# A four-layer graph network on one core: own rows, offsets and head weights of the edge pass rearranged

## The chip, the core and the metric

The kernel runs on one core of one Trainium2 chip. The metric is the device time of one execution in microseconds (us). Three executions of the kernel before took 2118.34 to 2124.54 us, with a median of 2122.25 us.

## The reference

3125 nodes with 256 features pass through four sublayers; in front of each stands a layer norm with ReLU, and its output is added to `x`. The 53125 edges are sorted by destination and contain a loop for each node. Cut to what matters here:

```python
x = x + h * sigmoid(node_vec1 * relu(coff[:, 0:1]) + relu(coff[:, 1:2]))    # L0, coff: attention over edges
x = x + relu(segment_sum(norm * (bn(h) @ W)[src], dst) + bias)              # L1, graph convolution with loops
# L2: only the first n edges; alpha has one row per edge, 4 heads
xt = (h @ W).reshape(n, 4, 64)
alpha = softmax(leaky_relu(a_l[row] + a_r[col], 0.01), axis=1)              # over the heads
x = x + broadcast(einsum('nh,nhd->nd', alpha[:n], xt[col[:n]]))             # the same for all heads
# L3: attention over the edges, and once more over own loops with the mean edge attributes
x_l, x_r = h @ W_l.T + b_l, h @ W_r.T + b_r
s = leaky_relu(x_l[src] + x_r[dst] + e_attr @ W_e.T, 0.2)                   # 256 columns, 4 heads of 64
alpha = softmax over the edges of a dst of einsum('ehc,hc->eh', s, att)
x = x + h3 + silu(segment_sum(alpha[..., None] * x_l[src], dst) + bias)     # h3: the normed input of L3
```

## The kernel before, in words

**Tiles.** Nodes lie in 25 tiles of 128 partitions. The sorted edges are cut into pieces of at most 128 edges that fall into one node tile; there are 440 of them, called items. For each item a one-hot matrix turns "row of an edge" into "row of a node" on TensorE. Everything is one program in which each engine has its own list of instructions, and waits on semaphores are written by hand; nothing reorders them. The program is a row of blocks (stages), and in a block each engine runs its own loop.

**Stages that the change touches**, in their order in time:

- The *GCN pass* (layer 1) goes over the 440 items: POOL gathers the edges' rows (L1181), PE multiplies them by a one-hot matrix (L1233) and DVE adds the product to the sums `acc` of the node tile (L1262). DVE clears `acc` before.
- The *layer-2 projection* loads the weights of layer 2, multiplies the attention vectors into them (four small matmuls, "the fold"), adds each node's own row to `acc` (POOL, L1310, `add_self`), forms the mean attributes `loop_attr`, and then runs each of the 25 tiles through a pipeline: DVE scales, adds and takes moments (L1360), ACT takes the root and writes the normed rows, PE turns and multiplies them, ACT copies the product, SP stores it.
- The *layer-2 update* gathers two tables' rows (POOL) in five groups of five node tiles. For a group DVE forms the logits (L1490), ACT the exponentials, DVE the shares, the weighted mean of heads, and the addition to `x`. This block also loads and folds the weights of layer 3 and spreads the biases to all partitions (`bias_rows`).
- The *layer-3 projection* is a pipeline over the 25 tiles again: `norm_tiles` on DVE, `norm_rows` on ACT (root L468, rows L476), turn and two products of 260 columns on PE (L497), DVE adds the biases and writes `h` (left product) and `xl_linear`, and the right product is split into three bf16 parts `xr_parts` (ACT L1547, DVE and POOL the differences).
- The *edge pass* (layer 3) is the largest block. It runs in steps; step `s` begins the pair of items 2s and 2s+1. Two steps make a quad (four items) and ten a group (20 items, five quads). The loops of the engines say at which step offset a piece of work stands: `for q in quads_at(s, 17): weigh(q)` is the weighing of quad q, 17 steps after its first step. There are 220 pair steps, and the 13 pairs of node tiles ("own pairs", for the loops with mean attributes) stand in steps 0 to 13.
- The *final stage* divides, applies SiLU and writes the output.

**One quad in the edge pass.** PE's `far` and ACT's `place` (L1926) make a place matrix for four items. PE's `sums` adds up in PSUM, for each of two items, three bf16 matmuls with `xr_parts` (L1821), the attributes (L1824) and the gathered row through an identity matrix (L1826, in f32). ACT's `bend` (L1938, L1939) writes the positive part to `soft`, DVE multiplies by the attention vector (`scale_soft`, L2027) and reduces to logits (`reduce_soft`, L2038). Once per group follow the maxima along the edges (`mask`, `scans`, `states`, `top`), a turn on PE, the exponentials on ACT (L1964, L1965) and `deposit`. Then DVE multiplies the gathered rows by the shares of the four heads (`weigh`, L2127), ACT copies the shares beside them (`beside`, L1974), PE makes the one-hot matrix with ACT (`near`, `make_onehots` L1932) and multiplies (`collect`, L1885), and DVE adds the product to `acc` (L2141).

**Names in the trace.** The ring of 44 gathered rows, `slots`, shows as `arena`; `soft`, `weighted`, `masks` and `terms` as `x`; `shares3`, `run` and `tops` as `wbuf`. `banks` is PSUM. PE may collect an item only when its one-hot matrix, its weighed rows and its shares are there:

```python
def collect(t):
    pe.wait_ge(onehots3, t // 4 + 1)
    pe.wait_ge(weighed3, t // 4 + 1)
    pe.wait_ge(beside3, t // 4 + 1)
    if t >= 2:
        pe.wait_ge(added3, t - 1)
```

## Time and profile before

| | profiled execution before |
|---|---|
| device time | 2118.02 us |
| span from first to last instruction | 2116.2 us |
| mean granted TensorE clock | 0.794 |
| PE (TensorE) busy | 1539.7 us, 73% |
| PEld (weight loads, beside PE) | 983.9 us, 46% |
| DVE (VectorE) busy | 1477.8 us, 70% |
| ACT (ScalarE) busy | 575.6 us, 27% |
| POOL (GpSimd) busy | 1137.7 us, 54% |
| DMA | 225.76 MB, mean 107 GB/s |

The busy shares are averages over all stages, which have different limits; what an edit is worth is read from its own stage. Busy time of PE is counted per matmul as modelled by the profiler, and the clock granted to TensorE is given as a share of full speed. The profile calls a wait by what ended it: `[1.94 <-PE banks L1826]` is 1.94 us of idle time, ended by PE writing `banks` in line 1826. The GCN pass ran from about 389 to 947 us, the layer-2 projection to 1011, the update to 1091, the layer-3 projection to 1160, the edge pass to 2042, and the final stage to the end.

### The profile page before, as it was taken

How to read it: one execution, taken by the hardware profiler on the slowest of the kernel's cores; microseconds unless marked ns; L12 is line 12 of the kernel's file. 1: busy time of each engine (PE TensorE's matmuls, PEld its weight loads, DVE VectorE, ACT ScalarE, POOL GpSimd, SP SyncE). 2: the span in 40 equal slices, each digit the busy share in tenths (PEclk: the TensorE clock that was granted, in tenths of full speed). 3: DMA queues.
4: the chain of work that ended last, by engine and by line, in shares of the span. 5: the costliest groups of instructions: out<-in, count | busy, mean ns of one | idle time of the engine just before them, and what ended most of it. 6: DMA issues, size and time to landing. Idle time of an engine off the chain costs nothing. (4 is left out here: it accounts for less than half of the span.)

```text
span 2116.2 us, 37047 instructions
## 1 busy us (share of the span) xinstructions
PE 1539.7 (73%) x8751; PEld 983.9 (46%) x8751; DVE 1477.8 (70%) x3627; ACT 575.6 (27%) x1486; POOL 1137.7 (54%) x1287
## 2 busy tenths in 40 slices
PE   0755467667766776776137799999999999999850
PEld 0644355333333333334025466666666666666520
DVE  4788788655555555548368347888878887888779
ACT  0422165200000000006026124333333333333323
POOL 3255200477777777772633515666656666666234
PEclk8555557777777767758569799999999999999965
DMA  5577401455555555442232413333433333333121
GB/s 123 169 190 190 117 6 38 124 153 136 144 144 146 137 144 153 131 119 61 69 101 59 100 37 88 99 105 98 106 95 104 99 102 101 104 99 99 50 72 55
DMA packets 267261, 225.76 MB, mean 107 GB/s; under 512 B 166167, under 2 KB 232786, under 8 KB 266217
## 3 DMA queue, kind: packets, MB, share of 16 engines
q0 software_dynamic: 45328, 123.85, 21.2%
q1 hardware_dynamic: 205961, 82.96, 15.8%
q10 hardware_dynamic: 15808, 17.04, 2.4%
q8 instruction: 69, 1.13, 0.2%
q14 instruction: 95, 0.78, 0.1%
HBM read 188.15 MB, written 35.49 MB: 106 GB/s over the span
## 5 line engine op out<-in xcount | busy, mean ns | idle before, releaser
L1714 POOL DMA_INDIRECT arena<-l_table,src_idx x440 | 484.6, 1101 | 338.4 <-PE banks L1826 116.3
L1181 POOL DMA_INDIRECT arena<-gcn_table,src_idx x440 | 418.8, 952 | 287.9 <-POOLq L1061 154.2
L1233 PE MATMUL banks<-arena,onehot 128*128 128x272 f32 x880 | 395.3, 573 | 164.7 <-issue 56.5
L1233 PEld LDWEIGHTS banks<-arena,onehot 128*128 128x128 f32 x880 | 192.5, 258 | 367.1 <-DVE onehot L1243 172.4
L1262 DVE TENSOR_TENSOR acc<-acc,banks 128x272 f32 x440 | 192.6, 438 | 236.5 <-PE banks L1233 232.8
L1885 PE MATMUL banks<-x,onehot 128*128 128x264 f32 x880 | 268.5, 425 | 28.2 <-ACT onehot L1932 18.7
L1938 ACT ACTIVATE x<-banks 128x512 f32<-128x512 f32 x233 | 138.8, 596 | 497.1 <-PE banks L1826 474.8
L1826 PE MATMUL banks<-arena,ident 128*128 128x260 f32 x880 | 271.8, 391 | 0.0
L2141 DVE TENSOR_TENSOR acc<-acc,banks 128x264 f32 x440 | 187.3, 426 | 71.6 <-DVE acc L2141 45.7
L1821 PE MATMUL banks<-xr_parts,place_ring 128*128 x1320 | 228.9, 281 | 5.3 <-ACT place_ring L1926 3.2
L1885 PEld LDWEIGHTS banks<-x,onehot 128*128 128x128 f32 x880 | 149.3, 194 | 94.4 <-issue 46.8
L2027 DVE TENSOR_TENSOR x<-x,tile_col 128x1040 f32<-128x1040 f32 (+1 forms) x123 | 144.4, 1176 | 64.2 <-ACT x L1939 64.0
L1821 PEld LDWEIGHTS banks<-xr_parts,place_ring 128*128 128x128 bf16 x1320 | 126.6, 99 | 97.1 <-issue 41.1
L1208 ACT CAST xr_parts<-xr_parts 128x512 bf16<-128x512 f32 x26 | 16.1, 618 | 492.8 <-DVE xr_parts L1248 492.8
L1826 PEld LDWEIGHTS banks<-arena,ident 128*128 128x128 f32 x880 | 136.0, 194 | 7.3
L1243 DVE TENSOR_SCALAR onehot<-iota_b,place_cols 128x128 f32<-128x128 bf16 x440 | 132.6, 302 | 9.5 <-PEq L1061 4.1
L830 PE MATMUL banks<-node_parts,place_ring 128*128 128x50 bf16 x1320 | 86.1, 215 | 68.9 <-DVE place_ring L858 66.4
L2038 DVE TENSOR_REDUCE wbuf<-x 128x16 f32<-128x1040 f32 x110 | 135.4, 1231 | 0.1
L497 PE MATMUL banks<-wbuf,arena 128*128 128x260 f32 (+3 forms) x500 | 131.0, 391 | 5.9 <-DVE arena L503 3.6
L2127 DVE TENSOR_TENSOR x<-arena,wbuf 128x1024 f32<-128x1024 f32 x110 | 134.0, 1218 | 0.0
L1824 PE MATMUL banks<-we_parts,place_ring 128*128 128x260 bf16 x440 | 122.3, 278 | 0.0
L497 PEld LDWEIGHTS banks<-wbuf,arena 128*128 128x128 f32 x500 | 96.8, 224 | 25.0 <-DVE arena L503 8.5
(359 smaller groups left out, 2202.7 us busy)
## 6 DMA issues: line engine op xcount, KB each, us to landing
acc<-src_rows_d SPq DMA_DIRECT2D x110, 128.0 KB, 3.7
acc<-dst_rows_d SPq DMA_DIRECT2D x110, 128.0 KB, 4.1
place_ring<-attr_parts_d SPq DMA_DIRECT2D x440, 32.0 KB
attr_parts_d<-xr_parts ACTq DMA_DIRECT2D x26, 384.0 KB, 3.4
arena<-gcn_table,src_idx POOLq DMA_INDIRECT x440, 2.8
arena<-l_table,src_idx POOLq DMA_INDIRECT x440, 2.9
arena<-edge_attr_d SPq DMA_DIRECT2D x110, 32.0 KB
x<-terms_d SPq DMA_DIRECT2D x220, 5.0 KB
```

The source lines that it names most:

```text
L497: ins = pe.matmul(bank[2 + slot * len(groups) + b][:, 0:hi - lo], ht_ring[:, slot, k, :], wbuf[:, k, lo:hi], start=(k == 0), stop=(k == CH ...
L1181: pool.indirect_dma_start(g_ring[:, t % RING, 0:FEAT], None, gcn_table, bass.IndirectOffsetOnAxis(ap=src_idx[:, t:t + 1], axis=0)).then_in ...
L1233: pe.matmul(bank[u % ACC_BANKS][:, 0:GCN_COLS], onehot[:, u, :], g_ring[:, u, :], start=True, stop=True).then_inc(summed1, 1)
L1262: dve.tensor_tensor(into, into, bank[t % ACC_BANKS][:, 0:GCN_COLS], ALU.add).then_inc(added1, 1)
L1714: pool.indirect_dma_start(slots[:, t % SLOTS, :], None, l3_table, bass.IndirectOffsetOnAxis(ap=src_idx[:, t:t + 1], axis=0)).then_inc(rows ...
L1821: pe.matmul(into, places, xr_parts[:, bass.ds(tiles[q][t % 4], 1), k, :].rearrange("p a f -> p (a f)"), start=(k == 0), stop=False)
L1826: ins = pe.matmul(into, ident[:], slots[:, t % SLOTS, :], start=False, stop=True)
L1885: pe.matmul(bank[6 + t % 2][:, 0:OUT_COLS], onehot[:, t % 8, :], weighted[:, t % 8, :], start=True, stop=True).then_inc(collected3, 1)
L1938: act.activation(into[:, :, :, 0:HEAD_DIM], sums[:, :, 0:FEAT].rearrange("p i (h d) -> p i h d", h=HEADS), ACT.Relu)
L2027: return dve.tensor_tensor(rows, rows, att_cols.unsqueeze(1).broadcast_to([P, n, L3_COLS]), ALU.mult)
L2038: dve.tensor_reduce(edge_logits[:, g % 2, :, 4 * k:4 * k + 4].rearrange("p h i -> p i h"), soft[:, q % 2, :, :].rearrange("p i (h d) -> p ...
L2141: dve.tensor_tensor(into, into, bank[6 + t % 2][:, 0:OUT_COLS], ALU.add).then_inc(added3, 1)
```

## The change

**Before the edge pass.** The loads and the fold of layer 2 move from the layer-2 projection into the GCN pass (`spread_heads`, `FOLD_AT`). The own rows are put into `acc` by one ACT copy at the start of that pass; this takes the place of DVE's clearing of these columns and of POOL's `add_self`. `loop_attr` is formed at the end of the layer-2 projection. The layer-2 update and the layer-3 projection, two blocks before, become one block: DVE's `update` of five tiles stands in front of the moments of its first tile, ACT's exponentials of the next group stand in front of a tile's root, ACT instead of DVE writes the left product to `h` and `xl_linear` and copies the turned tile, its bias is added by PE with a matmul of one contraction row, and the last difference of the three parts moves from POOL to DVE. Preparations of the edge pass (patterns, `we_parts`, constants) move into this block too.

**In the edge pass.** In odd steps PE's identity matmul of the gathered row is dropped, for both items; DVE adds the two gathered rows to the two PSUM banks instead (`fill`), and ACT bends after that. DVE weighs heads 0 and 1 (`DVE_HEADS = 2`); heads 2 and 3 are weighed by ACT, in `beside`, with eight `activation` calls of 64 columns whose scale is a column of `shares3`. A gather may write to its slot only when `beside` is done as well. The offsets of weighing, collecting and adding grow by one step, and DVE's adds no longer stand side by side. Of the 13 own pairs eight stand in the lead-in, in every second step, and five behind the last pair step. The numbers of the node tiles are loaded 20 items at a time instead of four.

```diff
+DVE_HEADS = 2
...
+                for dst, name in ((wbuf[:, :, 0:FEAT], "l2_w"), (wt2, "l2_wt"), (attn2[:], "l2_attn")):
+                    sp.dma_start(dst, io[name]).then_inc(l2_loads, 16)
+                sp.dma_start(row_b[:], io["l1_bias"].broadcast_to([P, FEAT])).then_inc(l2_loads, 16)
                 for c in range(EDGE_CHUNKS):
                     slot = c % 2
...
+                act.copy(acc[:, :, 0:FEAT], h[:]).then_inc(own_rows_in, 1)
...
                     u = t % RING
+                    if t == FOLD_AT:
...
+                c.link(dve.memset(acc[:, :, FEAT:GCN_COLS], 0.0))
+                c.link(dve.tensor_scalar(small[0][:], degree1[:], -1.0, 1.0, ALU.add, ALU.max))
+                c.link(dve.reciprocal(small[0][:], small[0][:]))
+                dve.wait_ge(own_rows_in, 1)
                 for t in range(ITEMS):
...
+                    if t == FOLD_AT // 2:
+                        spread_heads()
+                    if t == FOLD_AT + RING:
+                        dve.wait_ge(folded, 1)
+                        c.link(dve.tensor_copy(wbuf[:, :, FEAT:L2_COLS], bank[6][:, 0:16].rearrange("p (k n) -> p k n", k=CHUNKS)))
...
-                def add_self(t, slot, rnd):
-                    rows = acc[:, bass.ds(t, 1), 0:FEAT].rearrange("p a f -> p (a f)")
-                    pool.tensor_tensor(rows, rows, h[:, bass.ds(t, 1), :].rearrange("p a f -> p (a f)"), ALU.add
-                                       ).then_inc(self_added, 1)
-                tile_loop(pool, NODE_TILES, 5, add_self)
...
+                        pe.matmul(left, ht_ring[:, slot, k, :], wbuf[:, k, 0:L3_COLS], start=(k == 0), stop=False)
+                    pe.matmul(left, ones[0:1, :], bias3[0:1, 0:L3_COLS], start=False, stop=True).then_inc(s3.projected, 1)
...
+                def exps(k):
                     ts = slice(k * G2, (k + 1) * G2)
                     act.wait_ge(less2, k + 1)
                     act.activation(alpha[:, ts, :], alpha[:, ts, :], ACT.Exp).then_inc(exp2, 1)
+
+                def next_exps(t, slot, rnd):
+                    if t % G2 == G2 - 1 and t + 1 < NODE_TILES:
+                        exps((t + 1) // G2)
...
+                exps(0)
+                pipelined(act, [(0, next_exps), (0, root), (LAG_SCALE, rows), (LAG_SCALE + 1, turned_copy), (LAG_SCALE + 2, left)]
...
+                def update(k):
...
+                    dve.tensor_tensor(tile_x, tile_x, mean_head.unsqueeze(2).broadcast_to(all_heads), ALU.add).then_inc(x3_done, G2)
+
+                def updates(t, slot, rnd):
+                    if t % G2 == 0:
+                        update(t // G2)
...
+                norm_tiles(dve, s3, [(updates, (x3_done, 0))], None, None,
+                           later=[(1 + LAG_SCALE + 3, right), (1 + LAG_SCALE + 4, rest), (1 + LAG_SCALE + 5, last)])
...
+        def own_at(s, offset):
+
+            first, rest = divmod(s - offset, 2)
+            if rest == 0 and 0 <= first < OWN_FIRST:
+                return [first]
+            o, rest = divmod(s - offset - PAIR_STEPS, 2)
+            return [o + OWN_FIRST] if rest == 0 and 0 <= o < OWN_PAIRS - OWN_FIRST else []
...
-                        pe.matmul(into, attrs_turned[:, t // 4 % 2, t % 4, :], we_parts[:], start=False, stop=False)
-                        pe.wait_ge(rows3_in[t % (SLOTS // 2)], 16 * (t // (SLOTS // 2) + 1))
-                        ins = pe.matmul(into, ident[:], slots[:, t % SLOTS, :], start=False, stop=True)
+                        ins = pe.matmul(into, attrs_turned[:, t // 4 % 2, t % 4, :], we_parts[:], start=False, stop=s % 2 == 1)
+                        if s % 2 == 0:
+                            pe.wait_ge(rows3_in[t % (SLOTS // 2)], 16 * (t // (SLOTS // 2) + 1))
+                            ins = pe.matmul(into, ident[:], slots[:, t % SLOTS, :], start=False, stop=True)
...
-                    for q in quads_at(s, 16):
+                    for q in quads_at(s, 17):
                         near(q)
-                    for q in quads_at(s, 18):
+                    for q in quads_at(s, 19):
                         collect(4 * q)
                         collect(4 * q + 1)
-                    for q in quads_at(s, 19):
+                    for q in quads_at(s, 20):
                         collect(4 * q + 2)
                         collect(4 * q + 3)
-                    for g in groups_at(s, 11):
...
                     if q >= 2:
                         act.wait_ge(collected3, 4 * q - 4)
+                    for j in range(4):
+                        t = 4 * q + j
+                        for hd in range(DVE_HEADS, HEADS):
+                            d = slice(hd * HEAD_DIM, (hd + 1) * HEAD_DIM)
+                            act.activation(weighted[:, t % 8, d], slots[:, t % SLOTS, d], ACT.Identity,
+                                           scale=shares3[:, g % 2, 4 * k + j, hd:hd + 1])
                     act.copy(weighted[:, q % 2 * 4:q % 2 * 4 + 4, FEAT:OUT_COLS], shares3[:, g % 2, 4 * k:4 * k + 4, :]).then_inc(beside3, 1)
...
+                def fill(s):
+
+                    dve.wait_ge(summed3, s + 1)
+                    for t in (2 * s, 2 * s + 1):
+                        dve.wait_ge(rows3_in[t % (SLOTS // 2)], 16 * (t // (SLOTS // 2) + 1))
+                    at = 2 * s % SLOTS
+                    sums = banks[:, 2:4, 0:L3_COLS]
+                    dve.tensor_tensor(sums, sums, slots[:, at:at + 2, :], ALU.add).then_inc(filled3, 1)
...
+                    cols = DVE_HEADS * HEAD_DIM
+                    dve.tensor_tensor(weighted[:, q % 2 * 4:q % 2 * 4 + 4, 0:cols].rearrange("p i (h d) -> p i h d", h=DVE_HEADS),
+                                      slots[:, at:at + 4, 0:cols].rearrange("p i (h d) -> p i h d", h=DVE_HEADS),
+                                      shares3[:, g % 2, 4 * k:4 * k + 4, 0:DVE_HEADS].unsqueeze(3).broadcast_to([P, 4, DVE_HEADS, HEAD_DIM]),
                                       ALU.mult).then_inc(weighed3, 1)
...
 
                 for s in range(LAST_STEP + 1):
+                    for q in quads_at(s, 20):
+                        add(4 * q)
+                    for q in quads_at(s, 21):
+                        add(4 * q + 2)
+                    if s % 2 == 1 and s < PAIR_STEPS:
+                        fill(s)
                     for q in quads_at(s, 2):
                         scale_soft(q)
...
+                    for o in own_at(s, 4):
+                        own_scale(o)
+                        own_dot(o)
```

The first place is **ACT in two steps of the edge pass**. Before, in the order in which ACT issues them (`place_ring` is written by `place`, `x` from `banks` by `bend`, `x` from `wbuf` by `beside`, `onehot` by `make_onehots`):

```order
L1938 ACTIVATE x<-banks 128x8x64
L1939 COPY x<-banks 128x8
L1926 ACTIVATE place_ring<-banks,ones 128x512
L1974 COPY x<-wbuf 128x4x8
L1938 ACTIVATE x<-banks 128x8x64
L1939 COPY x<-banks 128x8
L1932 ACTIVATE onehot<-banks,ones 128x512
```

And the same two steps of the changed kernel:

```order
L2022 ACTIVATE x<-banks 128x8x64
L2023 COPY x<-banks 128x8
L2010 ACTIVATE place_ring<-banks,ones 128x512
L2069 ACTIVATE x<-arena,wbuf 128x64 x8
L2071 COPY x<-wbuf 128x4x8
L2022 ACTIVATE x<-banks 128x8x64
L2023 COPY x<-banks 128x8
L2016 ACTIVATE onehot<-banks,ones 128x512
```

Eight multiplies of 64 columns have come in between the even step's `place` and the copy of the shares, and the odd step's `bend` now stands behind them.

The second place is **PE in the second item of the step in which `near` stands**, an even step before and an odd one now. Before (the last of the three matmuls of L1821 with its register instruction, then the attributes, the gathered row, and `near` and `collect` of earlier quads):

```order
L1821 ISA
L1821 MATMUL banks<-xr_parts,place_ring 128x260
L1824 MATMUL banks<-we_parts,place_ring 128x260
L1826 MATMUL banks<-arena,ident 128x260
L1806 MATMUL banks<-a,x 128x128 x4
L1885 MATMUL banks<-x,onehot 128x264 x2
```

And changed:

```order
L1905 ISA
L1905 MATMUL banks<-xr_parts,place_ring 128x260
L1908 MATMUL banks<-we_parts,place_ring 128x260
L1890 MATMUL banks<-a,x 128x128 x4
L1973 MATMUL banks<-x,onehot 128x264 x2
```

The identity matmul of the gathered row is gone from the odd step, from both of its items; in even steps it still stands behind the attributes (now L1911). Before, it stood in every step.

The third place is **ACT in the layer-3 projection** (`small` is the root of a tile's variance, `arena` from `x` the normed rows, `xr_parts` the three bf16 parts). Before, for one tile and the begin of the next:

```order
L468 ACTIVATE small<-moments,eps_col 128x1
L476 ACTIVATE arena<-x,shift,rstd 128x256
L1547 CAST xr_parts<-arena 128x260 x3
L468 ACTIVATE small<-moments,eps_col 128x1
L476 ACTIVATE arena<-x,shift,rstd 128x256
```

And changed, for one tile and the start of the one after it where a new group of five begins (`tile_col` holds the logits of layer 2, `h` and `xl_linear` the left product, `arena` from `banks` the turned tile):

```order
L1549 ACTIVATE small<-moments,eps_col 128x1
L1555 ACTIVATE arena<-x,shift,rstd 128x256
L1569 COPY arena<-banks 128x256
L1561 COPY h<-banks 128x256
L1562 COPY xl_linear<-banks 128x4
L1567 CAST xr_parts<-arena 128x260 x3
L1541 ACT_TABLE_LOAD
L1541 ACTIVATE tile_col<-tile_col 128x20
L1549 ACT_TABLE_LOAD
L1549 ACTIVATE small<-moments,eps_col 128x1
```

ACT has three copies more per tile, and in four places the exponentials of the next group, with a table load ahead of them and one behind, stand in front of a tile's root.

## Rows read from the trace of the kernel before

**Rows 1.** Stages: us, busy us (instructions) of PE, PEld, DVE, ACT, POOL; TensorE clock share, DMA.
```profile
1091.00:1160.00 69.00, 56.62 (x250) 43.80 (x250) 57.74 (x229) 44.70 (x126) 18.04 (x28) 0.95 0.32 97
1280.00:1990.00 710.00, 689.20 (x3943) 450.68 (x3942) 579.49 (x1056) 267.10 (x739) 440.83 (x395) 0.99 0.38 100
1990.00:2042.00 52.00, 41.97 (x156) 23.56 (x154) 37.17 (x79) 9.48 (x26) 0.00 (x0) 0.77 0.01 1
```
**Rows 2.** Timeline of PE, edge pass: start us, us, line, op, tiles [idle before].
```profile
1601.12 1.16 PE L1885 MATMUL banks<-x,onehot 128*128 128x264 f32 x4
1602.12 0.50 PE L1821 MATMUL banks<-xr_parts,place_ring 128*128 x3
1602.56 0.60 PE L1826 MATMUL banks<-arena,ident 128*128 128x260 f32 x2
1603.00 0.50 PE L1821 MATMUL banks<-xr_parts,place_ring 128*128 x3
...
1608.71 0.50 PE L1821 MATMUL banks<-xr_parts,place_ring 128*128 x3
```
**Rows 3.** Timeline of ACT in the same microseconds of the edge pass.
```profile
1604.09 0.60 ACT L1938 ACTIVATE x<-banks 128x512 f32<-128x512 f32 x1 [1.94 <-PE banks L1826]
...
1604.62 0.70 ACT L1926 ACTIVATE place_ring<-banks,ones 128x512 bf16<-128x512 f32 x1
1605.20 0.23 ACT L1974 COPY x<-wbuf 128x32 f32<-128x32 f32 x1
```
**Rows 4.** Groups of DVE by line and shape: busy us, mean ns | idle before.
```profile
L2127 DVE TENSOR_TENSOR x<-arena,wbuf 128x1024 f32<-128x1024 f32 x110 | 134.0, 1218 | 0.0
L2027 DVE TENSOR_TENSOR x<-x,tile_col 128x520 f32<-128x520 f32 x12 | 8.4, 698 | 30.3 <-ACT x L1939 30.3
```
**Rows 5.** Timeline of ACT: small instructions with operands read from SBUF pointers.
```profile
971.42 0.30 ACT L468 ACTIVATE small<-moments,eps_col 128x1 f32<-128x1 f32 x1
971.62 0.59 ACT L476 ACTIVATE arena<-x,shift,rstd 128x256 f32<-128x256 f32 x1
...
1631.09 0.26 ACT L1964 ACTIVATE factor<-banks,hi_col 128x4 f32<-128x4 f32 x1 [0.77 <-PE banks L1877]
1631.25 0.31 ACT L1965 ACTIVATE wbuf<-banks 128x80 f32<-128x80 f32 x1
```
**Rows 6.** Timeline of POOL and DVE in the layer-2 projection.
```profile
947.22 18.46 POOL L1310 TENSOR_TENSOR acc<-acc,h  x24 [5.08 <-POOLq L1175]
...
957.37 1.57 DVE L1360 SCALAR_TENSOR_TENSOR acc<-acc,dinv,row_b 128x256 f32<-128x256 f32 x2 [0.16 <-DVE loop_attr L1354]
...
969.23 0.45 DVE L1360 SCALAR_TENSOR_TENSOR acc<-acc,dinv,row_b 128x256 f32<-128x256 f32 x1
```
**Rows 7.** Timeline of DVE, ACT and PE: layer-2 update, start of the layer-3 projection.
```profile
1029.95 0.17 DVE L1490 TENSOR_TENSOR tile_col<-tile_col,acc 128x20 f32<-128x20 f32 x1
...
1042.42 0.18 DVE L1490 TENSOR_TENSOR tile_col<-tile_col,acc 128x20 f32<-128x20 f32 x1 [5.34 <-DMA acc<-l_table,idx]
...
1091.13 1.28 ACT L468 ACT_TABLE_LOAD   x1 [6.57 <-PEq L1402]
...
1095.47 3.18 PE L497 MATMUL banks<-wbuf,arena 128*128 128x260 f32 x8
```
**Rows 8.** Timeline of PE: begin, lead-in and end of the edge pass.
```profile
1170.88 0.59 PE L1834 MATMUL banks<-ident,loop_attr 128*16 128x128 f32 x2 [8.03 <-DMA we_parts<-acc]
...
1187.20 0.50 PE L1844 MATMUL banks<-xr_parts,ident_b 128*128 128x260 bf16 x3
...
1190.67 0.38 PE L1834 MATMUL banks<-ident,loop_attr 128*16 128x128 f32 x2
...
1277.47 0.53 PE L1821 MATMUL banks<-xr_parts,place_ring 128*128 x3 [1.40 <-ACT place_ring L1926]
...
1995.13 0.60 PE L1826 MATMUL banks<-arena,ident 128*128 128x260 f32 x2
```

More of the change, by code:

```diff
@@ L1224, in _, with fold @@
             def _(pe):
+                def fold():
+                    pe.wait_ge(heads_ready, 1)
+                    pe.wait_ge(l2_loads, 64)
+                    for k in range(CHUNKS):
+                        for f in range(CHUNKS):
+                            ins = pe.matmul(bank[6][:, k * 8:k * 8 + 2 * HEADS], wt2[:, f, k * P:(k + 1) * P],
+                                            heads_of[:, f, :], start=(f == 0), stop=(f == CHUNKS - 1))
+                    ins.then_inc(folded, 1)
                 for t in range(ITEMS):
                     u = t % RING
+                    if t == FOLD_AT:
+                        fold()
                     if u % CHUNK == 0:
@@ L1450, in _ @@
+                pipelined(pe, [(0, turn), (1, multiply)])
             @block.scalar
             def _(act):
-                for k in range(GROUPS2):
+                def exps(k):
                     ts = slice(k * G2, (k + 1) * G2)
@@ L1582, in less, with rest @@
+                    dve.tensor_tensor(right_ring[:, slot, :], bank[3 + slot * 2][:, 0:L3_COLS], bias_right, ALU.add).then_inc(right_ready, 1)
+                def rest(t, slot, rnd):
                     dve.wait_ge(parts_made[0], t + 1)
```

542 lines of the change are left out of this document (276 added, 266 removed).

## The prediction

> **What bounds the kernel now.** I read the busy time by stage first, then timelines of single engines. Three quarters of what the change touches is the last big loop, the edge pass. There PE works 689.20 of 710 us at 0.99 of full clock, DVE 579.49 and ACT only 267.10 [rows 1]: PE is the bound, DVE stands close behind, ACT has room. The steps from 18 on run from 1277.47 to 1995.13 us [rows 8], 202 steps in 717.7 us, so 3.553 us a step and 35.5 us for a group of ten steps (five quads). A quad without group work takes 1602.12 to 1608.71 = 6.59 us [rows 2]; the group's own work adds 35.5 - 5 x 6.59 = 2.6 us. The projections before it are different: DVE (57.74 of 69 us) and PE (56.62) share the work [rows 1], and in the update DVE waits 5.34 us for each group of gathered rows [rows 7]. A faster PE is therefore worth something in the edge pass alone.
>
> **The pass: what PE loses.** An item takes PE 0.88 us (1602.12 to 1603.00), and its identity matmul, the gathered row, 0.44 us of that (1602.56 to 1603.00) [rows 2]. In odd steps both items of a pair lose it: 0.88 us a quad, 4.4 us a group. PE's floor is 35.5 x 689.20 / 710 - 4.4 = 30.1 us a group.
>
> **What DVE gets.** No row shows DVE adding two banks and writing them back to PSUM. The nearest, 128x520 in SBUF, took 698 ns [rows 4]; I take 0.70 for `fill` (bounds 0.6 and 1.2, the second being a 128x1024 multiply). `weigh` shrinks from 1.218 us [rows 4] to two heads, 0.70 by the same row. So five quads gain 5 x 0.70 and lose 5 x 0.52; from 35.5 x 579.49 / 710 = 29.0 DVE comes to 29.9 us a group. Its adds no longer stand in pairs that wait for each other. DVE and PE thus stand level at about 30, if nothing else binds.
>
> **What ACT gets, and what I take to bind.** `beside` gains eight multiplies of 64 columns with a scale read from a pointer. No row has this shape. A one-column instruction with one pointer lets the next start 0.20 us later (971.42 to 971.62) and one of four columns 0.16 (1631.09 to 1631.25) [rows 5]; 64 columns add some 0.05, since 512 let the next start 0.58 later (1604.62 to 1605.20) [rows 3]. So 0.21 to 0.25 us apiece; I take 0.25, since that row works from SBUF to SBUF as these do. Upper end: 0.40, the 0.59 of a 256-column instruction with two pointers [rows 5], less 192 columns, with no overlap at all. `beside` then lasts 8 x 0.25 + 0.23 = 2.23 us instead of 0.23 [rows 3].
>
> The Trainium skill ("ScalarE: Activation LUTs", Rules for kernel authors) says to give plain multiplies to VectorE, not ScalarE. By that rule the edit is a loss: DVE saves 0.52 us a quad and ACT pays 2.0. The idle time of ACT in this stage speaks against the rule as long as ACT's work is not in a loop with PE's; but it is.
>
> For PE may not collect a quad before `beside` has weighed it, and `beside` stands on ACT behind the even step's `bend` and `place`. That loop runs: even `sums` starts (1602.12), ACT starts to bend 1.97 us later (1604.09), reaches `beside` 1.11 us after that (1605.20) [rows 3], works 2.23, PE collects two items in 1.00 (1601.12 to 1602.12) [rows 2], and the next even `sums` starts. T = 1.97 + 1.11 + 2.23 + 1.00 = 6.31 us a quad. PE's odd `sums`, `near` and two other collects lie inside the wait. On the collects' far side some of the group's own work stays (carry, turn back, a longer load of tile numbers): I take 1.7 of the 2.6. So 5 x 6.31 + 1.7 = 33.25 us a group, 3.325 a step: **202 x (3.553 - 3.325) = 46 us**. With 0.21 apiece T is 5.99 and the gain 78; at DVE's and PE's floor (30.5 with some jitter) it is 102.
> What is late next is the gather: its slot is now free only after `beside` too. Four steps still lie between the release and the row's use, about 12.6 us; I cost it at nothing.
>
> **Lead-in.** Before, PE waited 8.03 us for `we_parts` and the first sums came after 1170.88 [rows 8]; those loads now lie in the stage before, so the pass starts **8 us** earlier. Steps 0 to 17 then took 106.6 us (to 1277.47) with 13 own pairs. An own pair is 3.47 us of PE (1187.20 to 1190.67) [rows 8]. After, two steps cost 2 x 0.88 + 2 x 0.44 for items, 0.4 for `far`, 3.7 for a pair and its turn, 6.7 together; eight such are 54, two steps without a pair 3, the group's first work and a slow clock at the start 8: 65. **41 us** less (30 to 48).
>
> **Tail.** Five pairs, 18 us of PE, meet a tail in which PE worked 41.97 of 52 us at 0.77 of the clock [rows 1]. Ten us hide in the idle time, and there is one step more: **9 us** lost (4 to 18).
>
> **Layer-2 projection.** The block began near 947.22, and DVE's first useful scaling was at 957.37 [rows 6], 10.2 us later. The fold that lay between is now done inside the GCN pass, where DVE and PE have pauses for a dozen short instructions. POOL's 24 adds lasted 18.46 us, and while they ran DVE needed 0.78 us for what later took 0.45 [rows 6]: some 3.5 us more. The end of the block hangs on stores and ACT as well, so **12 us** (8 to 15). If the ACT copy of the own rows came late, the GCN pass would lose those us at its start; it replaces a clearing of the same array by DVE.
>
> **The merged update and projection.** Taken apart, they ran from 1029.95 [rows 7] to about 1160 [rows 1], 130 us. Merging looks like hiding 69 us, but the rows say less. An update is 7.13 us of DVE (1042.42 - 5.34 - 1029.95) [rows 7]. ACT's exponentials for group k + 1 stand ahead of the root of tile 5k + 4, and that tile's variance stands behind the update on DVE. So rows, turns and products of the next tiles are queued behind the update: PE runs dry for about 6 us in each of four updates (7.13, plus 1.3 for a table load of 1.28 [rows 7], less what PE still has). Then it restarts at the lower clock: the first eight matmul records took 3.18 us [rows 7], against 8 x 0.22 at the full clock [rows 2]; 2 us lost each time. PE's tile is 56.62 / 25 = 2.26 us [rows 1], and with a bias matmul of 0.44 about 2.6. Sum: 3 for preparations moved here, 7 for the first update, 65, 4 x 8, and 12 to fill and drain (69 - 56.6 before): 120. **10 us** gained.
>
> **The sum** is 12 + 10 + 8 + 41 + 46 - 9 = 108 us, against the profiled execution's 2118.0: 2010. The median of the runs lies 4.2 above that execution, so 2014.
>
> **The rivals.**
> *The floor is reached.* If the eight multiplies overlap more deeply than 0.21, PE and DVE bind at 30.5 a group: 102 instead of 46, time 1958. For it: 0.16 between two instructions in one row; against it: that one read PSUM. Chance 0.20.
> *The merged stage pays.* If PE stays at the lower clock for all 25 tiles, as after the idle stretch before 1095.47, each tile costs 2.6 more; less what I have charged, 56 us: 2070. For it: PE now works in bursts; against it: it came back to 0.95 in the projection of before [rows 1]. Less of it, or table loads wholly in line, gives 2035 to 2070. Chance 0.22.
> The Trainium skill ("ScalarE: Activation LUTs", Table sets: the hidden batching unit) says to batch ACT calls by table set, and this stage alternates Exp and Sqrt five times. By the page's 2.66 us a switch ten switches are 27 us, against 5 in my sum: an estimate of 2036. The trace shows the 1.28 of one load, begun before its operand was ready.
> *ACT becomes the bound outright.* If the multiplies do not overlap, 0.40 each, `beside` lasts 3.43, T is 7.51, a group 39.25 and a step 3.925: 75 us lost instead of 46 won, 2118 - 62 + 75 + 4 = 2135, slower. It decides from 0.384 us apiece on, where T is 7.38 and eats the other 62 us. Against it: every pair of ACT rows overlaps. Chance 0.05.
> *Much smaller gain.* A stall that I don't see (gathers late, the tail longer) leaves 2080 to 2128: 0.05.
>
> **How the numbers follow.** My own case has 0.48 and by itself 1985 to 2035. The floor's case and the merged stage's each hold about 0.2, so the range takes in most of both, 1945 to 2075. About 0.3% (6 us) is what a measurement can tell from no change. Faster 0.92, the same 0.03, slower 0.05.
>
> **What would show it.** Right: PE's waits in the pass end on ACT's weighing line, about 0.7 us a quad; eight multiplies start 0.25 apart; a group takes 33 us; the merged stage shows PE gaps of 6 us at each update; sums start 8 us sooner. Wrong: PE without waits and a group at 31 or below; multiplies 0.35 and more apart; a merged stage that ends before 25 tiles x 2.6 allow, or a PE at half clock throughout; gathers named in PE's or DVE's waits.

## The result and the profile after

The changed kernel takes 2059.25 us (median of 4 runs, 2058.22 to 2060.97) against 2121.97 us before: a ratio of 0.9706, 95% interval 0.9690 to 0.9723. That is 63 us less, where 108 were forecast. The two profiled executions differ by 57 us in span (2116.2 and 2059.2), and every stage below is accounted for in these.

The stages after, by the view of windows (lead-in, steady steps, tail with the final stage); columns as in [rows 1]:

```profile
1151.80:1222.20 70.40, 62.85 (x363) 40.76 (x364) 40.24 (x53) 23.98 (x68) 41.12 (x41) 0.94 0.40 105
1222.20:1929.20 707.00, 609.08 (x3575) 401.42 (x3576) 577.42 (x1161) 453.65 (x1548) 427.96 (x396) 0.98 0.38 101
1929.20:2059.00 129.80, 49.00 (x228) 29.21 (x226) 104.43 (x220) 56.02 (x171) 39.94 (x50) 0.69 0.16 52
```

In the steady steps PE is now busy for 86% of the time instead of 97% [rows 1], so the matmuls did go; but the stretch is hardly shorter. The borders themselves are single rows of the timelines of DVE and PE: the first scaling in the layer-2 projection, the first update, the first sums of the edge pass, those of step 18, and the last matmul of step 219.

```profile
953.15 0.88 DVE L1356 SCALAR_TENSOR_TENSOR acc<-acc,dinv,row_b 128x256 f32<-128x256 f32 x2 [0.42 <-PEq L1185]
...
1024.10 0.18 DVE L1627 TENSOR_TENSOR tile_col<-tile_col,acc 128x20 f32<-128x20 f32 x1 [0.22 <-DVE hi_col L1618]
...
1151.86 0.83 PE L1905 MATMUL banks<-xr_parts,place_ring 128*128 x3 [1.10 <-ACT place_ring L2010]
...
1222.29 0.50 PE L1905 MATMUL banks<-xr_parts,place_ring 128*128 x3
...
1929.97 0.27 PE L1908 MATMUL banks<-we_parts,place_ring 128*128 128x260 bf16 x1
```

Against the borders before [rows 6 to 8] this is the account. Before, the pass is taken to begin with its first turn (1170.88), 0.7 us ahead of its first sums; counted from those, the second row would gain 0.7 us more and the third 0.7 less.

| stretch | before, us | after, us | difference | forecast |
|---|---|---|---|---|
| up to the first update | 1029.95 | 1024.10 | -5.9 | -12 |
| first update to the pass | 140.9 | 127.8 | -13.2 | -10 - 8 |
| lead-in, steps 0 to 17 | 106.6 | 70.4 | -36.2 | -41 |
| steps 18 to 219 | 717.7 | 707.7 | -10.0 | -46 |
| tail and final stage | 121.1 | 129.2 | +8.2 | +9 |

36 of the 51 us that are missing are missing in the steady steps. There a plain quad looks like this (timeline, all engines, most rows left out):

```profile
1448.59 0.50 PE L1905 MATMUL banks<-xr_parts,place_ring 128*128 x3
...
1450.56 0.60 ACT L2022 ACTIVATE x<-banks 128x512 f32<-128x512 f32 x1 [2.04 <-PE banks L1911]
...
1451.68 2.01 ACT L2069 ACTIVATE x<-arena,wbuf 128x64 f32<-128x64 f32 x8
...
1452.97 0.71 DVE L2108 TENSOR_TENSOR banks<-banks,arena 128x520 f32<-128x520 f32 x1 [0.91 <-PE banks L1908]
1453.58 0.42 DVE L2224 TENSOR_TENSOR acc<-acc,banks 128x264 f32 x1
1453.59 0.21 ACT L2071 COPY x<-wbuf 128x32 f32<-128x32 f32 x1
...
1454.05 1.13 PE L1973 MATMUL banks<-x,onehot 128*128 128x264 f32 x4 [0.80 <-DVE acc L2224]
...
1455.02 0.50 PE L1905 MATMUL banks<-xr_parts,place_ring 128*128 x3
```

The reader can add up the loop of the prediction: from the even step's sums (1448.59) 1.97 us to the bend, 1.12 to the weighing, 2.12 to the end of its copy (1453.80), 0.25 to the collect, 0.97 to the next sums: 6.43, against 6.31. The profile puts PE's wait down to DVE's add, since that ended last, at 1454.00, 0.2 us behind ACT's copy. One row cannot tell which of the two counts; many can. A quad in which the add ended only some 0.01 us before PE's start:

```profile
1467.39 0.21 ACT L2071 COPY x<-wbuf 128x32 f32<-128x32 f32 x1
1467.43 0.41 DVE L2224 TENSOR_TENSOR acc<-acc,banks 128x264 f32 x1
...
1467.86 1.13 PE L1973 MATMUL banks<-x,onehot 128*128 128x264 f32 x4 [0.91 <-DVE acc L2224]
```

In all 85 quads collected between 1334 and 1925 us PE's first collect starts 0.249 to 0.251 us after the end of ACT's copy, while the add ended anything from 0.01 to 0.19 us before. Where PE does wait for an add (all 122 waits at collects in the middle 600 us of the run e1_beside_early below), it starts 0.145 to 0.147 us behind it. So it is ACT's copy that lets PE go, in every quad, and the name that the profile gives is not the one that counts.

Eight multiplies start 0.24 us apart (2.01 us for eight, of which one lasts 0.35), where 0.25 was taken. `fill` takes 0.71, where 0.70 was.

The quads that carry a group's own work are longer. Worked out from the starts of ACT's `place` (one a quad), five successive quads take 7.03, 7.40, 6.42, 6.42 and 7.38 us, 34.65 together; before it was 6.57, 6.56, 6.56, 8.36 and 7.24, 35.29. In 6 of 19 groups the 7.40 is about 9.0. The rows of such a place:

```profile
1651.28 0.43 DVE L2196 TENSOR_TENSOR acc<-acc,factor 128x256 f32 x1 [0.45 <-issue]
...
1651.72 0.83 PE L1905 MATMUL banks<-xr_parts,place_ring 128*128 x3 [0.75 <-issue]
...
1652.56 1.07 PE L1911 MATMUL banks<-arena,ident 128*128 128x260 f32 x2
```

PE stands 0.75 us for nothing that the profile shows, which is where its 20 node tile numbers are loaded, and then works at about half speed (1.07 us for what takes 0.60 elsewhere). The granted clock (third number from the end) in the windows before and in that stretch:

```profile
1648.00:1651.50 3.50, 2.06 (x14) 1.19 (x11) 2.41 (x4) 2.73 (x11) 1.71 (x2) 1.00 0.59 154
1651.70:1655.30 3.60, 3.58 (x13) 2.12 (x13) 2.63 (x6) 0.00 (x0) 2.99 (x3) 0.53 0.36 97
```

0.53 is almost the lower level, 1.2 GHz; ahead of it PE had been busy for 2.06 of 3.5 us. In the 3.6 us behind the wait the granted clock was 0.53 to 0.55 in these 6 groups and 1.00 in the other 13.

### The profile page after: what moved, and what is told of

It reads as the page before. It is cut to its first block and busy times, and to the rows that moved or that the text cites. A ratio compares the mean times of both kernels' runs of the same rounds, so it can differ in the third digit from the quotient of the medians.

```text
span 2059.2 us, 36941 instructions
## 1 busy us (share of the span) xinstructions
PE 1463.6 (71%) x8359; PEld 931.7 (45%) x8359; DVE 1454.7 (71%) x3686; ACT 807.5 (39%) x2450; POOL 1090.2 (53%) x1237
## 5 line engine op out<-in xcount | busy, mean ns | idle before, releaser
L1811 POOL DMA_INDIRECT arena<-l_table,src_idx x440 | 472.9, 1075 | 379.1 <-ACT x L2071 166.3
L1259 PE MATMUL banks<-arena,onehot 128*128 128x272 f32 x880 | 405.1, 585 | 158.8 <-issue 58.1
L2022 ACT ACTIVATE x<-banks 128x512 f32<-128x512 f32 (+1 forms) x233 | 139.0, 597 | 294.7 <-PE banks L1911 235.7
L1905 PE MATMUL banks<-xr_parts,place_ring 128*128 x1320 | 221.3, 280 | 15.8 <-issue 14.7
L2069 ACT ACTIVATE x<-arena,wbuf 128x64 f32<-128x64 f32 x880 | 221.3, 347 | 1.3 <-issue 1.3
L2099 DVE TENSOR_TENSOR x<-x,tile_col 128x1040 f32<-128x1040 f32 (+2 forms) x123 | 144.1, 1172 | 8.7 <-ACT x L2023 8.7
L1911 PE MATMUL banks<-arena,ident 128*128 128x260 f32 x440 | 139.7, 401 | 0.0
L2108 DVE TENSOR_TENSOR banks<-banks,arena 128x520 f32<-128x520 f32 x110 | 77.1, 701 | 71.2 <-PE banks L1908 71.2
L831 PEld LDWEIGHTS banks<-node_parts,place_ring 128*128 128x128 bf16 x1320 | 71.1, 114 | 81.3 <-issue 46.9
L789 POOL TENSOR_TENSOR arena<-hi_col,iota_t 128x100 f32<-128x100 f32 x110 | 44.5, 404 | 82.3 <-ACT arena L776 55.8
```

Source lines behind the costliest of these rows:

```text
L831: pe.matmul(bank[slot][:, u * VALS:(u + 1) * VALS], place_ring[:, slot, 0, e], node_parts[:, part, :], start=(part == 0), stop=(part == 2))
L1259: pe.matmul(bank[u % ACC_BANKS][:, 0:GCN_COLS], onehot[:, u, :], g_ring[:, u, :], start=True, stop=True).then_inc(summed1, 1)
L1811: pool.indirect_dma_start(slots[:, t % SLOTS, :], None, l3_table, bass.IndirectOffsetOnAxis(ap=src_idx[:, t:t + 1], axis=0)).then_inc(rows ...
L1905: pe.matmul(into, places, xr_parts[:, bass.ds(tiles[t // G][t % G], 1), k, :].rearrange("p a f -> p (a f)"), start=(k == 0), stop=False)
L1911: ins = pe.matmul(into, ident[:], slots[:, t % SLOTS, :], start=False, stop=True)
L2022: act.activation(into[:, :, :, 0:HEAD_DIM], sums[:, :, 0:FEAT].rearrange("p i (h d) -> p i h d", h=HEADS), ACT.Relu)
```

## The experiments

All are edits of the changed kernel. My theory of the steady steps was the loop over ACT; the rivals were the wait that the profile names (DVE's adds behind `fill`) and the group's own work. "Steady" is the time from the fourth matmul of step 18's first item to that of step 219's first item, worked out from the timeline; before it is 716.3 us.

| run | us | ratio to before (95%) | steady, us | five quads of a group, us |
|---|---|---|---|---|
| as changed | 2059.25 | 0.9706 (0.9690-0.9723) | 706.9 | 7.03 7.40 6.42 6.42 7.38 |
| e1_beside_early | 2038.75 | 0.9605 (0.9589-0.9621) | 684.9 | 7.47 6.40 6.17 6.19 7.53 |
| e2_attrs_first | 2057.77 | 0.9685 (0.9666-0.9704) | 706.6 | |
| e3_tiles_by_four | 2041.16 | 0.9609 (0.9593-0.9625) | 688.1 | 7.03 6.42 6.43 6.42 7.82 |
| e4_dve_weighs_all | 2067.10 | 0.9747 (0.9728-0.9767) | 711.3 | 7.24 7.16 5.97 6.19 8.26 |
| e5_group_first | 2047.05 | 0.9657 (0.9628-0.9686) | 682.4 | 6.52 7.40 6.42 6.45 6.42 |
| e6_no_fill | 2052.70 | 0.9685 (0.9657-0.9713) | 694.0 | 7.03 7.46 6.43 6.46 7.14 |
| e7_spread_update | 2046.76 | 0.9654 (0.9627-0.9681) | 705.5 | 7.03 7.40 6.42 6.42 7.38 |
| e8_together | 2010.78 | 0.9485 (0.9452-0.9519) | 658.9 | 7.13 5.56 6.30 6.58 7.10 |
| e9_neither | 2033.82 | 0.9583 (0.9549-0.9617) | 669.0 | 6.95 6.35 6.36 6.46 7.21 |
| e10_no_early | 2007.54 | 0.9464 (0.9432-0.9497) | 662.5 | 6.43 6.45 6.42 6.94 6.56 |
| e11_three_heads | 2010.92 | 0.9476 (0.9447-0.9505) | 662.6 | 6.94 6.13 6.27 6.58 7.14 |
| e12_rest_alone | 2010.00 | 0.9469 (0.9449-0.9490) | 661.4 | 6.36 6.35 6.46 6.84 6.95 |

**e1_beside_early.** ACT weighs before it bends (and waits for the deposit only ahead of its last copy).

```diff
                 for s in range(LAST_STEP + 1):
+                    for q in quads_at(s, 18):
+                        beside(q)
                     if s < PAIR_STEPS:
                         bend(s)
...
-                    for q in quads_at(s, 18):
-                        beside(q)
```

> The changed kernel with one edit on ACT: the weighing of a quad stands ahead of the even step's bend and place instead of behind them, and only its last copy waits for the deposit. Theory (ACT's loop binds: even sums, bend, place, weighing, collect): the 2.0 us in which ACT idles before that bend take in the 2.1 us of weighing, so a plain quad falls from 6.42 us to PE's own work of about 5.9, and the time by 110 x 0.45 = 50 us to about 2010 (2000 to 2035). Rival (the profile's own name for PE's wait, DVE's add behind the fill, binds): the quad stays at 6.4, time 2050 to 2065.

The time lies between theory and rival. The loop was real: without it a plain quad falls to 6.17. But it falls by 0.25 and not by 0.5, since the next loop stands right behind. Timeline of one quad of this run:

```profile
1451.86 2.01 ACT L2068 ACTIVATE x<-arena,wbuf 128x64 f32<-128x64 f32 x8
...
1454.16 0.60 ACT L2022 ACTIVATE x<-banks 128x512 f32<-128x512 f32 x1 [0.18 <-PE banks L1911]
...
1456.62 0.69 DVE L2108 TENSOR_TENSOR banks<-banks,arena 128x520 f32<-128x520 f32 x1
...
1457.78 0.69 PE L1973 MATMUL banks<-x,onehot 128*128 128x264 f32 x2 [0.26 <-DVE acc L2224]
```

The weighing now lies in the time in which ACT waited for the even sums. PE's waits at the collects now start 0.145 us behind an add, which stands behind `fill` on DVE. So the rival's loop is there too, 0.25 us a quad below ACT's: in the changed kernel ACT's binds, in this run DVE's.

**e4_dve_weighs_all, e6_no_fill, e9_neither.** These undo the two headline edits one at a time and together: `DVE_HEADS = 4`; PE adding the gathered row in every step again, without `fill`; both.

```diff
-                        if s % 2 == 0:
-                            pe.wait_ge(rows3_in[t % (SLOTS // 2)], 16 * (t // (SLOTS // 2) + 1))
-                            ins = pe.matmul(into, ident[:], slots[:, t % SLOTS, :], start=False, stop=True)
+                        pe.wait_ge(rows3_in[t % (SLOTS // 2)], 16 * (t // (SLOTS // 2) + 1))
+                        ins = pe.matmul(into, ident[:], slots[:, t % SLOTS, :], start=False, stop=True)
...
-                    if s % 2 == 1 and s < PAIR_STEPS:
-                        fill(s)
```

> The changed kernel with DVE weighing all four heads and ACT none, all else as changed. Theory (ACT's loop binds): without the multiplies that loop is 4.5 us long; DVE's own work is then 6.1 us a quad and binds, the quad takes 6.1 to 6.3, time 2030 to 2055. Rival (DVE's adds and fill bind already): DVE's 0.53 us more a quad come on top, time about 2110.

> The changed kernel with the fill undone alone: PE adds the gathered row through the identity matrix in odd steps too, DVE fills nothing, ACT still weighs two heads. Theory (PE with 0.88 us more a quad is the bound again, as before the change): a plain quad takes 6.56 to 6.8 us instead of 6.42, time 2075 to 2105. Rival (ACT's loop of 6.42 holds the quad whatever PE does): 2055 to 2065, and the fill is worth nothing as the change stands.

> The changed kernel with both steady edits of the edge pass undone: PE adds the gathered row in every step, DVE fills nothing and weighs all four heads, ACT none; own pairs, offsets, the order of DVE's adds and all stages before stay as changed. Theory (PE without any wait takes 6.43 us a quad, which is what the loop over ACT gives too, so the two edits together bring the steady pass next to nothing): 2045 to 2060, as without the fill alone. Rival (they did bring what the steady pass gained): 2065 to 2075.

| | `fill` | no `fill` |
|---|---|---|
| ACT weighs two heads | 2059.25 | 2052.70 |
| DVE weighs all | 2067.10 | 2033.82 |

With `fill` in place, ACT's weighing gains 8 us; without it, it loses 19. Leaving out `fill` alone changes the time by less than the intervals can tell; its steady steps are 13 us shorter, though PE has 0.88 us more work a quad. With neither edit they are 38 us shorter than as changed; the lead-in takes 8 us more (78.8 against 70.8, in the same marks). Both edits together cost 25 us. The windows of 600 us in the middle of the pass show why, as changed and with neither edit:

```profile
1250.00:1850.00 600.00, 517.38 (x3043) 341.26 (x3044) 492.50 (x990) 383.95 (x1312) 369.32 (x343) 0.99 0.39 102
```

```profile
1250.00:1850.00 600.00, 600.00 (x3566) 411.37 (x3565) 516.28 (x955) 241.90 (x666) 379.42 (x361) 1.00 0.42 108
```

With neither, PE never waits, at full clock. With both, PE has less to do and stands 14% of the time in loops through ACT and DVE. e6_no_fill came out 2 us below its rival's range and by the rival's mechanism: in 51 of 85 quads PE's first collect still starts 0.25 us behind ACT's copy. e4_dve_weighs_all lies between theory and rival, and e9_neither below both: I had not thought that the two edits together could cost time.

**e3_tiles_by_four.** The numbers of the node tiles four at a time on PE and DVE.

```diff
-                    if 2 * s % G == 0:
-                        tiles[2 * s // G] = item_tiles(pe, 2 * s, G)
+                    if s % 2 == 0:
+                        tiles[q] = item_tiles(pe, 4 * q, 4)
```

> The changed kernel with the node tiles' numbers loaded four items at a time on PE and DVE in the edge pass, as before the change, instead of 20. Theory (20 loads at once stand in PE's loop, 0.75 us of idle time a group, and after some of them PE runs some 3.6 us at the lower clock, 1.6 us lost in each of 7 such places): up to 16 + 11 us gained, 2033 to 2045. Rival (the loads cost the same in smaller pieces): 2055 to 2063.

The quad of 7.40 falls to 6.42 and no quad of 9.0 is left; the granted clock of the middle 600 us is 1.00. A part comes back elsewhere (7.82 for 7.38). The 18 us lie in the range of the theory. In e9_neither, where nothing holds PE at the collects, the loads of 20 cost nothing, with PE busy throughout; in e6_no_fill, where ACT's copy still releases the collects, PE stands 17 times behind them in the middle 600 us, 14.4 us together. They hurt where a wait has just held PE.

**e5_group_first.** `spread_ends`, `carry` and `turn_back` behind the sums of their step.

```diff
                     if s < PAIR_STEPS:
                         sums(s)
+                    for g in groups_at(s, 14):
+                        spread_ends(g)
+                    for g in groups_at(s, 15):
+                        carry(g)
+                    for g in groups_at(s, 17):
+                        turn_back(g)
```

> The changed kernel with one edit in PE's order in the edge pass: the group's own small matmuls (spreading the ends, carrying, turning back) stand right behind the step's sums instead of behind its collects. Theory (the 2.6 us of group work stay whole because DVE and PE wait for each other there: DVE stands 1.05 us a group before its states, and the adds and the fill behind them are late): the quads of 7.38 and 7.03 us come down towards 6.5, 10 to 20 us gained, 2040 to 2050. Rival (the group's work simply takes that long wherever it stands): 2055 to 2062.

Two of the three long quads come down to 6.4 to 6.5, so 1.5 us of the group's work were waits. The steady steps are 24.5 us shorter, but the time only 12. The quads of about 9.0, the mark of the lower clock, rose from 6 to 8 of 19, and outside the steady steps the tail and final stage take 137.8 us where they took 129.2. In the tail the group's matmuls now stand ahead of the collects, PE waits there for DVE, and its rows behind that are longer:

```profile
1937.29 0.38 PE L1963 MATMUL banks<-falls,ones 4*128 4x4 f32 x2 [2.09 <-DVE wbuf L2179]
...
1938.22 1.18 PE L1933 MATMUL banks<-we_ext,place_ring 16*128 16x260 f32 x2
```

The second row takes 0.70 us elsewhere in the tail; the granted clock from 1938.2 to 1948.3 us is 0.51. All five runs with this edit have a tail and final stage of 136 to 144 us, the other eight of the changed kernel 126 to 132.

**e2_attrs_first.** The loads for layer 2 behind the first attributes.

```diff
                 for c in range(EDGE_CHUNKS):
                     slot = c % 2
+                    if c == 2:
+                        for dst, name in ((wbuf[:, :, 0:FEAT], "l2_w"), (wt2, "l2_wt"), (attn2[:], "l2_attn")):
+                            sp.dma_start(dst, io[name]).then_inc(l2_loads, 16)
```

> The changed kernel with one edit on SP's queue at the start of the GCN pass: the four loads for layer 2 are issued behind the first two loads of edge attributes instead of ahead of them. Theory (the first matmul, which came at 403.67 us after and at 396.90 before, waits for the attributes behind those loads): it comes at about 397 again, and the whole kernel gains 5 to 6 us, 2053 to 2055. Rival (the pass is held by ACT's copy of the own rows, which ends at 395.2): no change, 2058 to 2061.

As changed, SP issued the loads, then the attributes, and PE's first matmul came 6 us after that issue, at 403.67 (396.90 before the change). In the run with the loads behind, it came 2.1 us after the issue; ACT's copy marks the begin of the pass, 2.5 us later in this execution. SP, ACT and PE as changed, then in this run:

```profile
389.69 5.53 ACT L1226 COPY acc<-h 128x6400 f32<-128x6400 f32 x1 [2.33 <-PEq L1062]
...
395.43 0.57 SPq L1197 DMA_DIRECT2D wbuf<-in_l_w  x1
...
397.69 1.12 SPq L1203 DMA_DIRECT2D arena<-edge_attr_d  x2
...
403.67 8.91 PE L1259 MATMUL banks<-arena,onehot 128*128 128x272 f32 x24 [16.83 <-DMA arena<-edge_attr_d]
```

```profile
392.19 5.52 ACT L1227 COPY acc<-h 128x6400 f32<-128x6400 f32 x1 [2.33 <-PEq L1062]
...
397.92 0.94 SPq L1204 DMA_DIRECT2D arena<-edge_attr_d  x2
...
399.98 6.94 PE L1260 MATMUL banks<-arena,onehot 128*128 128x272 f32 x18 [10.63 <-DMA arena<-edge_attr_d]
```

From ACT's copy to the first scaling the GCN pass takes 557.8 us here and 563.5 as changed. The five runs with this edit have 556.5 to 559.8 there, the eight without it 560.3 to 563.5, so it brings some 1 to 7 us. The whole time is 1.5 us less than as changed, which its interval cannot tell from none.

**e7_spread_update.** The update in four pieces (logits; shares and weighted rows; mean; addition), in front of tiles 1 to 4 of the group before.

```diff
+                def updates(t, slot, rnd):
+                    k, at = divmod(t, G2)
+                    parts = (logits, weigh_rows, mean, add_mean)
...
+                    if at >= 1 and k + 1 < GROUPS2:
+                        parts[at - 1](k + 1)
```

> The changed kernel with layer 2's update of five tiles cut in four pieces, one in front of each of four tiles of the group before, and the exponentials moved to match. Theory (PE ran dry 8.0 us at each of four updates since the next tiles stand behind the update on DVE, and then lost 1.6 us at the lower clock): most of 4 x 9.6 = 38 us comes back, 25 to 38 us, 2021 to 2034. Rival (DVE's work as a whole bounds this stage): under 10 us, 2050 to 2060.

As changed, PE's row behind an update, a matmul after it, and the same matmul at the full clock:

```profile
1067.98 0.69 PE L1520 MATMUL banks<-ident,arena 128*128 128x128 f32 x2 [7.99 <-ACT arena L1555]
1068.46 1.94 PE L1530 MATMUL banks<-wbuf,arena 128*128 128x260 f32 x4
...
1072.81 1.04 PE L1530 MATMUL banks<-wbuf,arena 128*128 128x260 f32 x4
```

In pieces, the stretch from the first update to the pass takes 115.4 us instead of 127.8. As changed, PE's gaps at the four updates are 5.5, 8.0, 8.0 and 8.0 us (the expectation took 8.0 for all), and the tile behind each takes 1.5 to 2.0 us more at the lower clock: some 37 us. The gaps of 8 us are gone, so the update did starve PE; but only 12.4 of the 37 us came back. For one, PE begins later: its first turn comes 19.3 us after the first update instead of 10.1, since the second group's logits now stand ahead of the first tiles on DVE and wait for gathered rows:

```profile
1030.88 0.18 DVE L1628 TENSOR_TENSOR tile_col<-tile_col,acc 128x20 f32<-128x20 f32 x1 [4.04 <-DMA acc<-l_table,idx]
...
1038.95 0.69 PE L1520 MATMUL banks<-ident,arena 128*128 128x128 f32 x2 [21.78 <-ACT arena L1555]
```

For another, a gap of 2.3 us stays at two of the four updates (at 1067 and 1088 us; behind the first the granted clock is 0.53 for 10 us, behind the second 1.00), and ACT shows what fills it:

```profile
1063.88 1.28 ACT L1541 ACT_TABLE_LOAD   x1
1065.17 0.22 ACT L1541 ACTIVATE tile_col<-tile_col 128x20 f32<-128x20 f32 x1
1065.41 1.28 ACT L1549 ACT_TABLE_LOAD   x1
...
1067.54 0.69 PE L1520 MATMUL banks<-ident,arena 128*128 128x128 f32 x2 [2.32 <-ACT arena L1555]
```

Two table loads in line. As changed they lie under DVE's update (ACT then still waits 5.68 us for DVE's moments) and cost nothing. The Trainium skill ("ScalarE: Activation LUTs", What ACT_TABLE_LOAD costs) counts 2.66 us for a switch, a load of 1.28 and a drain of about 1.38; here the trace differs: the load starts 0.02 us behind the row before it, and only 1.28 shows.

**e8_together, e10_no_early, e11_three_heads, e12_rest_alone** combine the edits. e8 has e1, e2, e3, e5 and e7; e10 the same without e1; e11 is e10 with `DVE_HEADS = 3`; e12 is e9_neither with e2, e5 and e7.

> All edits at once: weighing ahead of the bend, attributes ahead of layer 2's loads, four numbers at a time, the group's matmuls behind the sums, and the update in pieces. Theory: the five act in different places and nearly add up (20 + 3 + 18 + 15 + 30 us), 1965 to 1990. Rival (the edits to the edge pass meet one floor of PE and DVE, about 6.1 us a quad): 1990 to 2010.

> All edits of the run before but the one on ACT's order: attributes ahead of layer 2's loads, four numbers at a time, the group's matmuls behind the sums, the update in pieces. Theory (with the group's work out of the way the loop over ACT holds all five quads at 6.42 to 6.5, and the early weighing only moved waits to the quad in which the shares come late, 7.1): a group takes 32.2 to 32.5 us instead of 32.75, time 1995 to 2008. Rival (the early weighing is worth its 20 us here as well): 2020 to 2030.

> The same four edits, and DVE weighs three heads, ACT one. Theory (the loop over ACT binds; four multiplies instead of eight take 0.95 us out of it, 5.5 us a quad, and then PE's 5.55 or DVE's 5.8 bind): a quad of 5.8 to 6.0, a group of 29 to 30.5 us, time 1950 to 1975. Rival (PE's wait for DVE's adds binds at about 6.2 whatever ACT does): 1990 to 2005.

> The kernel of the run with neither steady edit, and with it the attributes ahead of layer 2's loads, the group's matmuls behind the sums, and the update in pieces. Theory (PE runs through a quad in 6.36 us without a wait, the group's 1.5 us of extra are waits between DVE and PE that the other order removes, the update's gaps close): a group comes from 33.3 to about 32.2 us, and with 12 and 4 us from the stages before the time is 1990 to 2002. Rival (PE is busy throughout, so the group's extra is PE's own work and stays): 2012 to 2020.

All four end at 2007 to 2011 us, 5.2 to 5.4% under the kernel before and 48 to 52 under the changed one; they are not apart by their intervals, and nothing adds up to the sums expected: e10 lies in its theory's range, e8 just above its rival's, e11 6 us above its rival's. Part of what is missing is the tail, 7 to 15 us longer than as changed in all four, as in e5_group_first. In e10 the loop over ACT holds the plain quads at 6.42 again, as expected; in e8 and e11 PE waits for DVE's adds (plain quads of 6.1 to 6.3), the mechanism of e11's rival; in e12 PE is busy for all of the middle 600 us, so there the extra 1.2 us a group are PE's own, as its rival had it; its time lies between its two expectations because the stages before gave what they should. Three different bounds give 32.7 to 33.1 us a group.

## Why the prediction was right, and where it was not

**Direction and range: right.** 2059 lies in the range, above the likeliest case's own (1985 to 2035) and inside what I gave to "the merged stage pays", though that case did not happen. That the range held is luck in this respect: it was made so wide for another stage than the one that fell short.

**The pass: wrong by 36 of 46 us.** The loop over ACT was there, 6.43 us instead of 6.31: the 0.25 us from the copy's end to the collect were left out, and the weighing was 0.11 shorter than taken. Over five quads that is 0.6 us a group. The step that failed most is "some of the group's own work stays (...): I take 1.7 of the 2.6". 2.55 stayed, and 0.5 a group (6 x 1.6 / 19) came on top for the lower clock behind the loads of 20 numbers, which I did not cost at all. I had named the longer load of numbers, but given it no term of its own: loading four at a time takes 18.8 us out of the steady steps, 0.9 us a group (e3_tiles_by_four). And the group's own matmuls were not the work of fixed length that I took them for: 1.5 us of it were waits (e5_group_first). 0.6 + 0.85 + 0.5 is 1.95 us a group; 1.8 a group are missing (35.0 for 33.25).

**What PE loses: right and worth nothing.** The 0.88 us a quad did leave PE, yet e6_no_fill is no slower: the loop over ACT gives 6.43 us there too, with all of PE's matmuls, and PE's own work without a wait is 6.35 (e9_neither). The prediction's first sentence on the pass, PE is the bound since it works 689 of 710 us, was the weak one. Nearly the same matmuls in e9_neither need 33.3 us a group instead of 35.3, with PE busy for all of it: what counted as busy before was 1 us a group more than e9_neither needs, and 1 us more stood idle. The idle 1 us has a name in the trace before: in the middle 600 us PE waits 16 times, 15.7 us together, for ACT's one-hot matrix (L1932), and never in e9_neither. Which of the moved offsets, the split adds or the longer loads gave those 2 us was not separated.

**The rule on multiplies.** The Trainium skill ("ScalarE: Activation LUTs", Rules for kernel authors) gives plain multiplies to VectorE. e9_neither against e6_no_fill agrees (19 us lost on ACT), e4_dve_weighs_all against the change does not (8 us gained): it depends on whether DVE has `fill` on PE's path. I set ACT's idle time against the rule and costed the loop, but took PE's 35.5 us a group of before for work; against the 33.3 us that PE needs (e9_neither) the loop over ACT loses (35.0).

**Lead-in and tail: right** (36 for 41, and 8 for 9). **Merged stage: right in kind.** Gaps of 5.5, 8.0, 8.0 and 8.0 us and 1.5 to 2.0 us each at the lower clock were 37 us, where 4 x (6 + 2) was taken; a tile is 2.76 (the matmul of 1072.81 to that of 1081.08 are three tiles), where 2.6 was. First update to pass gained 13 instead of 18, about half of it in this stage and half at the begin of the pass, where PE still waits 8.1 us for a transfer (now `terms_d`). The rival of a PE at the lower clock throughout is refuted: the matmuls that took 1.94 us behind the update take 1.04 one tile later, and the granted clock from 1072.5 to 1083.0 us is 1.00.

**Layer-2 projection: the term missed what it moved.** The work left the projection as costed (from the pass's first matmul to the first update 620.4 us instead of 633.1), but its four loads went ahead of the attributes on SP's queue, and the GCN pass began to multiply 6.8 us later, 0.8 of which the stage before it had brought. I had counted the dozen instructions and not the transfers.

**Rivals.** ACT without overlap is refuted by 0.24 us apiece. "The floor is reached" fails since no loop let PE reach it. No wait of PE or DVE in the steady steps names a gather.

## What to carry to other kernels

A busy share of 97% doesn't show how little time an engine needs: nearly the same matmuls counted about 34 us a group before and 33.3 in e9_neither. An experiment that gives the engine its work back tells. Where two releasers of a wait end close together, compare many places: the one that counts keeps the same distance to the start behind it. When work leaves the bound engine, write down the loop of waits that is next, and the one after that: here the loops over ACT and DVE stood at 6.43 and 6.2 us a quad and PE's own work, with nothing moved off it, at 6.35, so taking out 0.88 us on PE or 2 us on ACT gave little. Count a moved block's transfers on their new queue, and keep short serial pieces (20 register loads) away from an engine that a wait has just held.

## What the runs showed of the hardware

- Eight ACT multiplies of 128x64 with a scale from an SBUF pointer start 0.24 us apart, 2.01 us for eight; one alone shows 0.35.
- DVE adds a 128x520 SBUF operand to two PSUM banks in place in 0.71 us.
- PE's first collect of a quad starts 0.249 to 0.251 us after the end of the ACT copy that releases it (85 quads of the changed kernel), and 0.145 to 0.147 us after the end of a DVE add that does (122 waits of e1_beside_early).
- The same wait of 0.75 us on PE was followed by 3.6 us at a granted clock of 0.53 to 0.55 in 6 of 19 groups and of 1.00 in the other 13; with PE never idle (e9_neither, e12_rest_alone) the clock was 1.00 throughout the middle 600 us.
- Attributes issued behind four loads reached PE's first matmul 6.0 us after their issue, ahead of them 2.1 us.
